# Four graph layers on one core: tables, node projection and loads of the first layer in one block

### Which function is being tuned?

```python
def reference(x, src, dst, edge_attr_2, edge_attr_64, ...):
    def _L0_gnn_ref(x, edge_attr, edge_index, Wq, bq, Wk, bk, We, be, Wv, bv):
        Qh = (x @ Wq.T + bq).reshape(n, H, D)
        Kh = (x @ Wk.T + bk).reshape(n, H, D)
        Vh = (x @ Wv.T + bv).reshape(n, H, D)
        Ee = (edge_attr @ We.T + be).reshape(-1, H, D)
        score = (Kh[src] * Qh[dst] * (1.0 / np.sqrt(D)) * Ee).sum(-1)
        score = jnp.exp(jnp.clip(score, -5.0, 5.0))
        msg = Vh[src] * score[..., None]
        wV = jax.ops.segment_sum(msg, dst, num_segments=n)
        return wV.reshape(n, H * D)
    ...
    x = _layernorm(x + _L0_gnn_ref(x, edge_attr_64, edge_index, ...), axis=-1)
    x = _layernorm(x + _L1_gnn_ref(x, edge_index), axis=-1)
    x = _layernorm(x + _L2_gnn_ref(x, L2_gnn_attn_w, src, dst), axis=-1)
    x = _layernorm(x + _L3_gnn_ref(x, edge_attr_2, src, dst, ...), axis=-1)
    return x
```

### What does the change do?

All preparations stand in one block. TensorE turns the weights first, turns x behind the edge rows, and multiplies in two parts around the spreading of the minima; ScalarE copies x and takes K, V and Q, the scale of K now being in the weights. SyncE writes the tables from the same block as soon as the last projection is taken, then the edge tables, and then loads the weights of the later layers. dst_i is loaded behind the short loads. The counts are cleared in parts by GpSimd, VectorE and ScalarE, and the turned x and the rows of edges lie in their room. The wait for the stored edge tables stands behind the loop's loads. Left out below are the semaphores' names and some of the small loads of weights.

```diff
@@ -204,22 +204,32 @@
...
-        tab_flat = tab[:, :, :].rearrange("p t f -> p (t f)")
-        lo_f, hi_f, dst_f = (tab_flat[:, i * TB * P:(i + 1) * TB * P].rearrange("p (k e) -> p k e", k=TB) for i in range(3))
-
+        lent = count_i.bitcast(fp32)
+        xT0 = lent[:, NT * 2 * D:NT * 2 * D + NP]
+        rows_at = NT * 2 * D + NP
+        lo_f, hi_f, dst_f = (lent[:, rows_at + i * TB * P:rows_at + (i + 1) * TB * P].rearrange("p (k e) -> p k e", k=TB) for i in range(3))
+        free_at = rows_at + 3 * TB * P
+        by_pool, by_dve = free_at + 5000, free_at + 7500
+        XT0 = [range(t, min(t + MT, NT)) for t in range(0, NT, MT)]
+        MM0 = [range(t, min(t + 2, NT)) for t in range(0, NT, 2)]
         with nc.Block() as block:
             @block.gpsimd
             def _(pool):
@@ -229,24 +239,44 @@
                 nc.gpsimd.affine_select(out=ident[:, :], in_=ident[:, :], compare_op=ALU.not_equal, fill=1.0,
                                         base=0, pattern=[[-1, P]], channel_multiplier=1).then_inc(s_const, 1)
 
-                nc.gpsimd.memset(count_i[:, NT * 2 * D:], 0)
+                nc.gpsimd.memset(count_i[:, free_at:by_pool], 0)
 
             @block.sync
             def _(sp):
                 full = (G - 1) * ST
                 head = (TB - 1) * P * P
+                whole = TE - (TB - 1) * P
+                sp.dma_start(src_r[:, 0:TB - 1, :], src[0:head].rearrange("(k r e) -> r k e", r=P, e=P)).then_inc(s_graph, 16)
                 sp.dma_start(dst_r[:, 0:TB - 1, :], dst[0:head].rearrange("(k r e) -> r k e", r=P, e=P)).then_inc(s_graph, 16)
-                sp.dma_start(src_r[:, 0:TB - 1, :], src[0:head].rearrange("(k r e) -> r k e", r=P, e=P)).then_inc(s_graph, 16)
-                sp.dma_start(dst_i[:, 0:G - 1, :], dst[0:full].rearrange("(g p c) -> p g c", p=P, c=C)).then_inc(s_graph, 16)
                 sp.wait_ge(s_zero, 1)
-                whole = TE - (TB - 1) * P
                 for into, of in ((dst_r, dst), (src_r, src)):
-                    sp.dma_start(into[0:whole, TB - 1, :], of[head:TE * P].rearrange("(r e) -> r e", e=P)).then_inc(s_tail, 16)
-                    sp.dma_start(into[whole:whole + 1, TB - 1, 0:E - TE * P], of[TE * P:E].rearrange("(a e) -> a e", a=1)).then_inc(s_tail, 16)
-                sp.dma_start(webd_row[0:D, 0:D], We).then_inc(s_tail, 16)
-                sp.dma_start(webd_row[D:P, D:P], We).then_inc(s_tail, 16)
-                sp.dma_start(xrow[0:NL, NT - 1, :], x[(NT - 1) * P:N, :]).then_inc(s_tail, 16)
-                sp.dma_start(dst_i[0:PL, G - 1, :], dst[full:E].rearrange("(p c) -> p c", c=C)).then_inc(s_tail, 16)
+                    sp.dma_start(into[0:whole, TB - 1, :], of[head:TE * P].rearrange("(r e) -> r e", e=P)).then_inc(s_gtail, 16)
+                    sp.dma_start(into[whole:whole + 1, TB - 1, 0:E - TE * P], of[TE * P:E].rearrange("(a e) -> a e", a=1)).then_inc(s_gtail, 16)
+                sp.dma_start(xrow[0:NL, NT - 1, :], x[(NT - 1) * P:N, :]).then_inc(s_xtail, 16)
+                sp.dma_start(webd_row[0:D, 0:D], We).then_inc(s_w, 16)
+                sp.dma_start(webd_row[D:P, D:P], We).then_inc(s_w, 16)
+                sp.dma_start(be_row[:, :], be.rearrange("(a n) -> a n", a=1).to_broadcast([BF, D])).then_inc(s_rest, 16)
+                sp.dma_start(dst_i[:, 0:G - 1, :], dst[0:full].rearrange("(g p c) -> p g c", p=P, c=C)).then_inc(s_edges, 16)
+                sp.dma_start(dst_i[0:PL, G - 1, :], dst[full:E].rearrange("(p c) -> p c", c=C)).then_inc(s_edges, 16)
+                by_tile = "(t p) f -> p t f"
+                sp.wait_ge(s_taken, len(MM0))
+                sp.dma_start(kv_tab.rearrange(by_tile, p=P), tab[:, :, :]).then_inc(s_stored, 16)
+                sp.dma_start(q_tab[0:NP, :].rearrange(by_tile, p=P), qt[:, :, :]).then_inc(s_stored, 16)
+                sp.dma_start(q_tab[NP:NP + W, :], tmp[0:W, 0, :]).then_inc(s_stored, 16)
+                sp.wait_ge(s_flat, 1)
+                for i, t in enumerate((tile_lo[:, :, :].rearrange("p g c -> p (g c)"), tile_hi[:, :, :].rearrange("p g c -> p (g c)"), tile_dst)):
+                    sp.dma_start(edge_tab[i], t).then_inc(kept, 16)
+                sp.wait_ge(s_lo, 1)
+                sp.dma_start(lo_tab.rearrange("(k r) e -> r k e", r=P), lo_rows.rearrange("p (k e) -> p k e", k=TB)).then_inc(kept, 16)
...
+                sp.dma_start(wm[:, 0, :], W_m1).then_inc(s_rest, 16)
...
+                sp.wait_ge(s_stored, 16 * 3)
+                sp.wait_ge(s_rest, 16 * 8)
 
             @block.scalar
             def _(act):
@@ -257,21 +287,27 @@
                 act.dma_start(wrow[:, 3, :], W_fc).then_inc(s_w, 16)
                 for i, b in enumerate((bk, bv, bq)):
                     act.dma_start(wcat[D:D + 1, i * D:(i + 1) * D], b.rearrange("(a n) -> a n", a=1)).then_inc(s_w, 16)
-                act.dma_start(be_row[:, :], be.rearrange("(a n) -> a n", a=1).to_broadcast([BF, D])).then_inc(s_w, 16)
...
-                act.dma_start(wm[:, 0, :], W_m1).then_inc(s_w, 16)
...
-                act.wait_ge(s_rows, 1)
-                nc.scalar.activation(lo_rows.rearrange("p (k e) -> p k e", k=TB), lo_f, ACT.Copy)
                 act.wait_ge(s_wt, 1)
-                nc.scalar.activation(wcat[0:D, :], bank[3][0:D, 0:3 * D], ACT.Copy)
+                act.wait_ge(s_w, 16 * 9)
+                nc.scalar.activation(wcat[0:D, 0:D], bank[3][0:D, 0:D], ACT.Copy, scale=DH ** -0.5)
+                nc.scalar.activation(wcat[D:D + 1, 0:D], wcat[D:D + 1, 0:D], ACT.Copy, scale=DH ** -0.5)
+                nc.scalar.activation(wcat[0:D, D:3 * D], bank[3][0:D, D:3 * D], ACT.Copy)
                 nc.scalar.activation(wfcT[:, 0:D], bank[3][0:D, 3 * D:4 * D], ACT.Copy)
-                nc.scalar.activation(webd[:, :], bank[4][:, 0:P], ACT.Copy)
-                act.wait_ge(s_x, 16)
+                nc.scalar.activation(webd[:, :], bank[4][:, 0:P], ACT.Copy).then_inc(s_wcopied, 1)
+                for k, ts in enumerate(XT0):
+                    act.wait_ge(s_turned, k + 1)
+                    nc.scalar.activation(xT0[0:D, ts[0] * P:(ts[-1] + 1) * P], bank[3 + k % 2][0:D, 0:len(ts) * P], ACT.Copy).then_inc(s_copied, 1)
+                for k, ts in enumerate(MM0):
+                    act.wait_ge(s_done, k + 1)
+                    ps = bank[5 + k % 2][:, 0:len(ts) * 3 * D].rearrange("p (t n) -> p t n", n=3 * D)
+                    nc.scalar.activation(tab[:, ts[0]:ts[-1] + 1, :], ps[:, :, 0:2 * D], ACT.Copy)
+                    nc.scalar.activation(qt[:, ts[0]:ts[-1] + 1, :], ps[:, :, 2 * D:3 * D], ACT.Copy).then_inc(s_taken, 1)
+                nc.scalar.activation(lo_rows.rearrange("p (k e) -> p k e", k=TB), lo_f, ACT.Copy).then_inc(s_lo, 1)
+                act.drain()
+                act.wait_ge(s_tiles, 1)
+                for at, end in ((NT * 2 * D, free_at), (by_dve, count_i.shape[1])):
+                    nc.scalar.activation(lent[:, at:end], zeros_b[:, 0:1].to_broadcast([P, end - at]), ACT.Copy)
 
             @block.vector
             def _(dve):
@@ -284,19 +320,22 @@
                 nc.vector.memset(ones[:, :], 1.0)
                 nc.vector.memset(edge_col, EDGE)
                 nc.vector.memset(zeros_b[:, :], 0.0)
+                nc.vector.memset(xT0[D:D + 1, :], 1.0)
+                nc.vector.memset(tmp[0:W, 0, :], 0.0)
+                dve.drain().then_inc(s_ones, 1)
                 nc.vector.memset(span[:, :], 0.0)
                 nc.vector.memset(base0[:, :, :], 0.0)
                 nc.vector.memset(lowest[:, :], NONE)
+                nc.vector.memset(count_i[:, by_pool:by_dve], 0)
                 dve.wait_ge(s_const, 3)
                 nc.vector.tensor_copy(iota[:, :], iota_i[:, 0:P])
                 nc.vector.tensor_scalar(iota_neg[:, :], iota_i[:, 0:P], -1.0, None, ALU.mult)
                 nc.vector.tensor_copy(iota_key[:, :], iota_i[:, :])
-                dve.wait_ge(s_graph, 48)
-                dve.wait_ge(s_tail, 16 * 8)
+                dve.wait_ge(s_graph, 32)
+                dve.wait_ge(s_gtail, 16 * 4)
 
                 nc.vector.tensor_scalar(lo_r, src_r, P - 1, None, ALU.bitwise_and)
                 nc.vector.tensor_copy(dst_f, dst_r)
-                nc.vector.tensor_copy(dst_rel0[:, :, :], dst_i[:, :, :])
                 dve.drain()
                 nc.vector.tensor_copy(lo_f, lo_r)
                 dve.drain()
@@ -312,10 +351,11 @@
                     nc.vector.tensor_copy(flat[:, 4 * P:G * C], bank[b1][:, 0:rest])
                 nc.vector.tensor_copy(tile_dst[:, 0:4 * P], bank[6][:, :])
                 nc.vector.tensor_copy(tile_dst[:, 4 * P:TL], bank[7][:, 0:rest])
-                dve.drain()
-
+                dve.drain().then_inc(s_flat, 1)
                 nc.vector.tensor_reduce(lowest[:, 0:G * GG], tile_rel0[:, :, :], AX.X, ALU.min)
                 dve.drain().then_inc(s_base, 1)
+                dve.wait_ge(s_edges, 32)
+                nc.vector.tensor_copy(dst_rel0[:, :, :], dst_i[:, :, :])
```

(89 more changed lines are left out.)

### What does the profiler show before the change?

How to read it: one execution, slowest core, us unless ns; L and a number is a source line. 1 busy time by engine, 2 the same in 40 slices (tenths; PEclk the granted TensorE clock), 3 DMA queues, 4 the chain that set the end, 5 groups by cost and what they waited for, 6 DMA issues and landing times. The chain is left out here.

```text
span 2206.4 us, 44520 instructions
## 1 busy us (share of the span) xinstructions
PE 1461.5 (66%) x13123; PEld 1240.9 (56%) x13123; DVE 1404.2 (64%) x3541; ACT 978.9 (44%) x2206; POOL 1283.7 (58%) x1362
## 2 busy tenths in 40 slices
PE   1376777767667666666608936916649787968692
PEld 1255555655555555555508926914538777867682
DVE  6577777777777777777785678844364334434444
ACT  0154444445445444444409416901045555646560
POOL 2277777777777777777600004510677777777740
PEclk8698888888888888888858978955567676767775
DMA  3333333333333333333200000011232222222110
GB/s 39 107 80 84 79 83 80 78 84 79 83 79 79 83 79 83 79 78 83 55 0 2 0 2 1 2 37 17 56 82 48 47 47 47 57 47 47 38 17 16
DMA packets 125315, 120.60 MB, mean 55 GB/s; under 512 B 83887, under 2 KB 89558, under 8 KB 125066
## 3 DMA queue, kind: packets, MB, share of 16 engines
q0 software_dynamic: 39072, 66.01, 14.1%
q1 hardware_dynamic: 66230, 48.93, 7.6%
q10 hardware_dynamic: 19892, 4.11, 1.0%
HBM read 113.29 MB, written 5.65 MB: 54 GB/s over the span
## 5 line engine op out<-in xcount | busy, mean ns | idle before, releaser
L640 POOL DMA_INDIRECT shared<-kv_tab,idx x784 | 765.4, 976 | 312.5 <-issue 238.7
L833 PE MATMUL bank<-key_hot,lo_hot 128*128 128x350 f16 x784 | 185.9, 342 | 295.0 <-DVE count L702 230.5
L2039 POOL DMA_INDIRECT count<-att_tab,count x320 | 317.9, 993 | 97.6 <-issue 97.6
L833 PEld LDWEIGHTS bank<-key_hot,lo_hot 128*128 128x128 f16 x784 | 55.7, 97 | 383.2 <-issue 369.7
L702 DVE TENSOR_TENSOR count<-count,bank 128x350 f32 x392 | 205.4, 524 | 81.9 <-issue 42.5
L766 ACT ACTIVATE lo_dist<-iota_neg,tile_lo 128x128 f16<-128x128 f32 x784 | 238.5, 389 | 0.0
L2239 ACT ACTIVATE shared<-shared 128x128 f32<-128x128 bf16 x352 | 144.9, 482 | 137.7 <-PE bank L2316 132.8
L687 DVE TENSOR_SCALAR key_hot<-iota_key,tile_key 128x350 f16<-128x350 f16 x784 | 196.2, 321 | 0.0
L2350 PE MATMUL bank<-count,tab 128*66 128x88 f32 x1100 | 133.3, 306 | 53.3 <-DVE count L2156 53.3
L2350 PEld LDWEIGHTS bank<-count,tab 128*66 128x66 f32 x1100 | 130.6, 196 | 53.7 <-DVE count L2156 53.7
L848 PE MATMUL bank<-hots,msg 128*65 128x64 f32 x1568 | 159.7, 280 | 0.0
(11 more groups left out here) (435 smaller groups left out, 3201.4 us busy)
## 6 DMA issues: line engine op xcount, KB each, us to landing
shared<-in_edge_attr SPq DMA_DIRECT2D x97, 256.0 KB, 3.1
shared<-kv_tab,idx POOLq DMA_INDIRECT x784
shared<-lo_tab SPq DMA_DIRECT2D x22, 512.0 KB, 3.7
count<-att_tab,count POOLq DMA_INDIRECT x320
qwin<-q_tab ACTq DMA_DIRECT2D x196, 16.0 KB
count<-v_win SPq DMA_DIRECT2D x1, 2352.0 KB
g_edge<-att_tab,count POOLq DMA_INDIRECT x110
kv_tab<-count SPq DMA_DIRECT2D x1, 1600.0 KB, 7.2
```

Source lines behind the costliest of these rows:

```text
L640: nc.gpsimd.indirect_dma_start(kv[:, s, c, :], None, kv_tab, bass.IndirectOffsetOnAxis(ap=idx[:, s, c:c + 1], axis=0)).then_inc(kv_in[s], 16)
L833: last = nc.tensor.matmul(bank[6 + q % 2][:, 0:KC], lo_hot[:, c, :], key_hot[:, c, :], start=i == 0, stop=i == GT - 1)
L2039: nc.gpsimd.indirect_dma_start(ring[s][:, j, 0:D + 2], None, att_tab[1], bass.IndirectOffsetOnAxis(ap=src_i[:, t:t + 1], axis=0)).then_inc ...
```

### How fast was the old version?

| what | value |
|---|---|
| median of 3 executions | 2211.38 us |
| lowest, highest | 2208.0, 2212.71 us |
| profiled execution, its own time | 2208.44 us |
| its span | 2206.4 us |
| mean granted TensorE clock | 0.771 of full |
| busy PE, DVE, ACT, POOL | 1461.5, 1404.2, 978.9, 1283.7 us |

### Did it help?

New time over old: 0.9841, so faster.

| | before | after |
|---|---|---|
| median of 4 executions | 2212.05 us | 2176.55 us |
| lowest, highest | 2208.0, 2216.03 us | 2171.62, 2182.63 us |
| ratio, 95% interval | | 0.9841 [0.9809, 0.9873] |
| profiled execution, its span | 2208.44, 2206.4 us | 2178.74, 2176.9 us |
| mean granted TensorE clock | 0.771 | 0.774 |

The kernel is 1.6% faster, and the interval of the ratio excludes 1. These are lines of the timeline after the change, with the same columns as the earlier trace rows.

A forecast was written before the change was run, and what follows sets the result against it. GpSimd's 784 gathers, about 1003 us, were taken to pace the first attention, so time moves with the first gather: 89.74 to 59.5 us, a gain of 30 us. Thus 2211.4 - 30 = 2181 us, range 2174 to 2190.

The forecast's parts named there:

- the gathers pace the stage: First attention, from the first gather on: GpSimd's 784 gathers of 976 ns with 0.30 us of issue take about 1003 us.
- the tables start at 9 us: Start of the index tables on VectorE: at 9 us instead of 21.21, 12 us earlier.
- The cause named first: SyncE queue at the start: dst_i's slow load of 15.8 us, ahead of the small tail loads, held the tables until 21.21 us.
- The cause named with it: Clearing before the tables: GpSimd now clears 5,000 columns instead of 16,900, named with the later load for the earlier start.
- four pairs of the projection ahead of the spread cost 1.5 us: TensorE before the spread of the group minima: four inserted pairs move that point from 28 to 29.5 us.
- the last projection is taken at 37.5 us: End of the projection: the nine pairs left take 7.5 to 8 us, so the last is taken at about 37.5 us.
- x's turns hide beside VectorE: TensorE's transposes of x, during VectorE's work: they hide beside it, with no time of their own given.
- the weights behind the stores add 3.5 us: Stores before the next stage, 14.96 us before: weights loading behind them add about 3.5 us, so the block ends at 56 us.
- it takes 3.8 us from the border to the first gather: From the block's end to the first gather: 3.8 us as before (85.90 to 89.74), so the gather comes at 59.5 us.
- dst_i might land too late: dst_i's load, started at about 5 us: if it ends after VectorE asks at 22 us, a few us of gain go.
- ScalarE's clearing and VectorE's span chain end before the stores: Preparation before the first attention: both of these end before the stores; no size given.
- The way to slower that the prediction named: Last 17 slices: granted clock of 0.5 to 0.7 falls by hundredths, matmul stages grow 35 us, 2216 us; chance of slower 0.02.

The follow-up runs named there:

- a third kernel: The new kernel with the big load of dst_i moved back to third in the SyncE queue, ahead of the short tail loads: 2181.38 us, ratio 0.9885.

### Why was the prediction right, and which terms were off?

The main cause of the gain is that the node projection now runs beside VectorE's index tables. With only TensorE's order put back, so that x is turned and multiplied behind the tables in the same block, the first gather came at 74.17 us instead of 57.69, 16.48 us later, and the kernel took 2189.12 us, 18.1 us under the kernel before, where the new one was 30.6 and 35.5 us under it in its two sessions. A small part of the 16.48 us is a lower clock: TensorE was granted 0.50 from 21 to 38 us in that run, and its first 16 turns of x took 3.22 us instead of 2.39. The whole shift of the first gather is 32.05 us, and it sums as 16.5 for the overlap, 8.7 for the rest of the one block (the difference between that run and the kernel before), 11.2 for the earlier start of the tables and 1.6 for a shorter way from the border to the gather, less 6.0 for the stores' and weights' stretch. The 8.7 us are read off two traces and not shown as the borders' price: 6.3 of them lie in the wait ahead of x's turns, with a 2.73 us clear for the row of ones in it, and 1.6 in a shorter way from the first product to the first store (12.02 to 10.40 us).

Point by point:

- That the gathers pace the stage, and the time moves with the first one: right. They took 1003 us from first to last before and after (89.7 to 1092.8, 57.7 to 1060.4), 976 ns each.
- That the tables start at 9 us: measured 9.98. The cause named first, dst_i's load ahead of the short loads, is confirmed with 7.4 us of the 11.2: with that load alone put back in third place, the next issue stalled for 12.03 us and the tables started at 17.39. The cause named with it, GpSimd's clear of 16,900 columns, isn't settled. With a clear of 11,012 columns the tables started 1.4 us later, and before, the casts behind the clear ended at 16.37 us, so with the new order of the loads that clear would by estimate still have held the tables until some 16.4 us.
- That four pairs of the projection ahead of the spread cost 1.5 us: mis-sized. The spread waited 1.0 us for them, but the copy of the minima came at 27.75 us and, with the whole projection moved away, at 28.24: the clock was at 0.50 there, and the 8 matmuls of the spread took 2.08 us instead of 1.06, which made up for the wait. From the tables' start to this copy it took 17.77 us, where the prediction had 20.5.
- That the last projection is taken at 37.5 us: measured 34.7, early by the term above and by nine pairs at 0.78 us. Before, the pairs had taken 0.85 us each with VectorE taking the results.
- That x's turns hide beside VectorE: right. They ran from 18.05 to 22.24 us, and the minima were turned at 23.30, as soon as VectorE had them.
- That the weights behind the stores add 3.5 us: mis-sized. Their seven issues alone took 4.92 us, the queue waited 1.6 us more for their landing, for which the prediction has no term, and the way from the first store to the loop's block grew by 6.02 us. With the seven loads put back at the start on ScalarE's queue it was 14.73 us, where it was 14.70 before the change (the 14.96 us that the prediction took for it are VectorE's idle time); the gather came 5.76 us earlier, and the kernel took 2171.23 us.
- That it takes 3.8 us from the border to the first gather: measured 2.24. The 3.84 held a wait of 1.6 us for the stored edge tables, as the SyncE queue's waits of the kernel before show, and that wait now stands behind the loop's loads; the prediction had this in the diff and kept the old number.

```profile
SPq L614 <- DMA lo_tab<-hot: 1.6, 1, 1.6
```

- That dst_i might land too late: it did not. Its cast on VectorE ran at 23.33 us, right behind the reduction, with no wait ahead of it.
- That ScalarE's clearing and VectorE's span chain end before the stores: right. They ended at 43.89 and 37.35 us, the issues of the stores at 44.04.
- The sum (its terms add up to 59.8 us for the first gather, where it put 59.5): 30 us forecast, 32.05 measured at the first gather, 29.5 in the spans of the two traces and 35.5 in the medians. The errors in the terms, -2.8 us at the start of the stores, +2.3 on the way from there to the border and -1.6 behind the border, partly cancel, so the good sum owes something to luck and isn't proof of each term. The traces' spans differ from the gathers' shift since the 2,100 us behind the first gather vary by some us between executions.

The way to slower that the prediction named, a lower clock in the last stages, did not come: the granted clock was 0.71 against 0.70 over the last 940 us, and 0.774 against 0.771 over the span. A clock effect exists, but in the preparation itself: with GpSimd doing the whole clear, the pairs of matmuls took 1.28 us instead of 0.78, because the granted clock was 0.50 from about 26 us on. That kernel took 2180.23 us beside 2174.19 for the new one. What makes the clock fall there stays open.

### What carries over to other kernels?

When one engine paces a long loop, read the start-up as a chain to its first instruction and cut it at events that both versions have; each piece can then be put back alone. Before a border between blocks, count a small load as its issue plus its landing (seven of them cost 5.8 us here), and put loads that nobody needs soon on a queue that is idle early. A load of very many small pieces belongs behind the short loads that somebody waits for, because the queue stood still behind it, here for 9.5 to 13.7 us. A clear on another engine can be a bound of its own behind the load that ends last, and shows only when that load is gone.

### What did the runs show of the hardware?

- VectorE's cast of 128x128 from int32 took 0.15 us alone, but 4.24 us and 12.97 us beside a GpSimd clear, ending within 0.1 us of the clear's end each time (11.07 and 15.98 us), while VectorE's clears ran beside it at their usual 0.48 to 2.73 us. The Trainium skill, GPSIMD Engine Reference, section Specifications, says that GpSimd's interfaces to SBUF are shared with VectorE and contended by VectorE instructions in a two-port mode or with two SBUF inputs. The trace agrees in that the cast and the clear did not run side by side, and the cast waited for the whole of the clear; in which mode the cast ran no run here shows.
- The SyncE queue's next issue behind dst_i's load (388 KB in runs of 32 bytes) stood still for 9.58, 12.03 and 13.70 us in three kernels, wherever the load stood, with GpSimd's clear over or not. Behind the loads of 384 KB in runs of 512 bytes at the queue's start the next issue came within 0.1 us. The length of the runs and the loads already under way were not tried apart.
- TensorE's clock stayed at 0.50 for 12 us in which the engine was busy for all 12.00 us (pairs of fp32 matmuls of 65x192 columns), and with the same work in the same order, its projection begun 0.8 to 1.2 us earlier, it stayed at 1.00. The Trainium skill, TensorE: Matmul & The Clock Gate, section "What's actually happening", says that the throttled state is the default and that activity releases it, with two levels only. The two levels agree with the 1.00 and 0.50 here; the release did not come in these 12 us, and the measurement decides. The kernel with the lower clock had its first gather 7.3 to 7.6 us later, of which 1.3 to 1.4 us were the later start of its tables. In a third kernel the tables started 7.4 us later and the projection ran at 1.00, so the later start alone doesn't bring the lower clock.
